# One core, two transformer layers: wide stationaries, one PSUM read per score unit, and a table of places for the jobs of the middle head pairs

## What was changed

The scores' buffer is read one time. ScalarE makes the float32 `prob` first, gives the buffer back, waits for its own write, and then makes `prob_hi` by a copy out of SBUF; GpSimd waits for that copy by a semaphore of its own.

The stationary operand of the shift's transposition is now 128 columns wide (`wide_max`, zero but for the 8 columns), and the three bias rows are now 128 rows, zero but for three. Zeroing them is two new instructions at the start.

The 42 jobs of a middle pair take their half steps from a table, `JOB_AT`, where 42 jobs meet a stretch of 80 half steps (pairs 2 to 6, five pairs). The planner now expects a unit's buffer back after half of ScalarE's time for the unit, so it hands out other buffers.

```diff
+JOB_AT = (0, 2, 3, 5, 7, 9, 11, 14, 15, 17, 19, 21, 21, 23, 25, 29, 31, 33, 33, 36, 38, 42, 44, 45, 47, 47, 48, 51, 53, 56, 58, 60, 61, 64, 66, 67, 67, 71, 73, 75, 77, 79)
...
-    at = [begin + k * (end - begin) // len(jobs) for k in range(len(jobs))]
+    if len(jobs) == len(JOB_AT) and end - begin == 2 * PAIR_UNITS:
+        at = [begin + k for k in JOB_AT]
+    else:
+        at = [begin + k * (end - begin) // len(jobs) for k in range(len(jobs))]
...
-        free[b] = clock[reader]
+        free[b] = clock[reader] - (drain // 2 if isinstance(what, Unit) else 0)
...
-        self.neg_max = at("neg_max", small + 3840, [P, 2, 2, 4], F16)
+        self.wide_max = kept.enter_context(nc.sbuf_tensor("wide_max", [P, 2, P], F16))
+        self.neg_max = [self.wide_max[:, i, 0:8].rearrange("p (a r) -> p a r", r=4) for i in range(2)]
...
-        self.bias3 = keep("bias3", [3, 6 * P], BF16)
+        self.bias3 = keep("bias3", [P, 6 * P], BF16)
...
-                pe.matmul(out[0:8, 512:512 + P], m.neg_max[:, job.group % 2, :, :].rearrange("p a r -> p (a r)"),
-                          m.ident16[:], start=True, stop=True).then_inc(ride_full, 1)
+                pe.matmul(out[:, 512:512 + P], m.wide_max[:, job.group % 2, :], m.ident16[:], start=True, stop=True)\
+                    .then_inc(ride_full, 1)
...
-            pe.matmul(out, t.bias3[:, c], t.onesb[0:3, :].unsqueeze(1).broadcast_to([3, 4, P]), start=True, stop=False)
+            pe.matmul(out, t.bias3[:, c], t.onesb[:].unsqueeze(1).broadcast_to([P, 4, P]), start=True, stop=False)
...
             act.wait_ge(full[u.buf], u.turns + 1)
-            if i >= HI_RING:
-                act.wait_ge(weighed, i - HI_RING + 1)
-            act.activation(m.prob_hi[i % HI_RING][:, 0:u.width], src, ACT.Exp, scale=EXP_SCALE)
             if i >= PROB_RING:
                 act.wait_ge(low, i - PROB_RING + 1)
             act.activation(m.prob[i % PROB_RING][:, 0:u.width], src, ACT.Exp, scale=EXP_SCALE)\
                 .then_inc(free[u.buf], 1)
+            act.wait_ge(free[u.buf], u.turns + 1)
+            if i >= HI_RING:
+                act.wait_ge(weighed, i - HI_RING + 1)
+            act.activation(m.prob_hi[i % HI_RING][:, 0:u.width], m.prob[i % PROB_RING][:, 0:u.width], ACT.Copy)\
+                .then_inc(prob_high, 1)
...
+        dve.memset(m.wide_max[:], 0.0)
...
+        pool.memset(t.bias3[:], 0.0).then_inc(t.zeroed, 1)
...
-            pool.wait_ge(free[u.buf], u.turns + 1)
+            pool.wait_ge(prob_high, i + 1)
```

More of the change, by code:

```diff
@@ L652, in attention @@
     ride_full, ride_placed = sem("ride_full"), sem("ride_placed")
-    low = sem("low")
+    prob_high, low = sem("prob_high"), sem("low")
     weighed = sem("weighed")
@@ L758, in turn_shift @@
             pe.wait_ge(consts, 8)
-            pe.matmul(out[0:8, 0:P], m.neg_max[:, job.group % 2, :, :].rearrange("p a r -> p (a r)"), m.ident16[:],
-                      start=True, stop=True).then_inc(full[job.buf], 1)
+            pe.matmul(out[:, 0:P], m.wide_max[:, job.group % 2, :], m.ident16[:], start=True, stop=True).then_inc(full[job.buf], 1)
         def run(job):
@@ L843, in project @@
                 pe.wait_ge(t.bias_ready, 48)
-                pe.matmul(out, t.onesb[0:3, :], t.bias3[:, FF:FF + D].unsqueeze(1).broadcast_to([3, 4, D]),
+                pe.matmul(out, t.onesb[:], t.bias3[:, FF:FF + D].unsqueeze(1).broadcast_to([P, 4, D]),
                           start=True, stop=False, skip_group_check=True)
@@ L889, in down @@
                 start("down", g)
-                pe.matmul(out, t.onesb[0:3, :], t.bias3[:, FF + D:FF + 2 * D].unsqueeze(1).broadcast_to([3, 4, D]),
+                pe.matmul(out, t.onesb[:], t.bias3[:, FF + D:FF + 2 * D].unsqueeze(1).broadcast_to([P, 4, D]),
                           start=True, stop=False, skip_group_check=True)
@@ L1209, in maxima @@
                 dve.wait_ge(free[job.buf], job.turns + 1)
-                dve.tensor_reduce(m.neg_max[:, g % 2, :, :], m.part_max[:, g % 2, :, :, 0:g + 1], AX, ALU.max,
+                dve.tensor_reduce(m.neg_max[g % 2], m.part_max[:, g % 2, :, :, 0:g + 1], AX, ALU.max,
                                   negate=True).then_inc(neg_max_ready, 1)
@@ L1502, in gpsimd @@
         pool.memset(t.onesb[:], 1.0).then_inc(t.zeroed, 1)
+        pool.memset(t.bias3[:], 0.0).then_inc(t.zeroed, 1)
         pool.iota(t.iota[:], [[1, EXPERTS]], base=0, channel_multiplier=0, allow_small_or_imprecise_dtypes=True)\
             .then_inc(t.zeroed, 1)
-        pool.wait_ge(t.zeroed, 4)
+        pool.wait_ge(t.zeroed, 5)
         pool.affine_select(out=t.tri[:], in_=t.onesb[:], compare_op=ALU.is_ge, fill=0.0, base=0, pattern=[[1, P]],
                            channel_multiplier=-1).then_inc(t.zeroed, 1)
-        pool.wait_ge(t.zeroed, 5)
+        pool.wait_ge(t.zeroed, 6)
         pool.memset(t.root[:], float(ROOT_BITS + 2 ** 22)).then_inc(t.zeroed, 1)
         pool.memset(t.eps[:], EPS).then_inc(t.zeroed, 1)
-        pool.wait_ge(t.zeroed, 7)
+        pool.wait_ge(t.zeroed, 8)
         def make_low(u):
             i = u.index
-            pool.wait_ge(free[u.buf], u.turns + 1)
+            pool.wait_ge(prob_high, i + 1)
             if i >= LOW_RING:
@@ L1606, in load_early @@
             sp.dma_start(t.wg[:], ins["L1_ffn_Wg"]).then_inc(t.early, 16)
-            sp.wait_ge(t.zeroed, 5)
+            sp.wait_ge(t.zeroed, 6)
             clear_rows(sp, t)
@@ L2000, in scalar @@
     def scalar(act):
-        act.wait_ge(t.zeroed, 7)
+        act.wait_ge(t.zeroed, 8)
         act.activation(t.spare[:], t.eps[:], ACT.Sqrt)
```

## What the kernel has to compute

```python
q, k, v = x @ Wq, x @ Wk, x @ Wv              # 16 heads of 64
attn = softmax(q @ k.T / 8 + causal)          # 2048 x 2048 for each head
out  = (attn @ v) @ Wo + bo
ffn0 = relu(x @ q(W1).T + b1) @ q(W2).T + b2  # q: ternary weights, d_ff = 512
attn1: 16 heads of 4, quantised weights and activations
ffn1:  top-1 of 16 experts, at most 128 tokens each, 128 -> 512 -> 128, times the gate
```

## Where the time went without the edit

| | |
|---|---|
| three runs, us | 883.08, 891.82, 892.15 |
| span of the profiled execution, us | 880.1 |
| median of the runs less that span, us | 11.7 |
| TensorE matmul busy | 788.2 us, 90% |
| TensorE weight load busy | 513.6 us, 58% |
| VectorE busy | 621.2 us, 71% |
| ScalarE busy | 637.6 us, 72% |
| GpSimd busy | 640.8 us, 73% |
| mean granted TensorE clock | 0.949 of 2.4 GHz |

### One profiled run, no edit

One profiled execution on the slowest core, in us unless ns is written; L12 is line 12 of the kernel. 1 busy time (PEld: TensorE's weight loads), 2 busy tenths in 40 slices (PEclk: granted clock), 3 DMA queues, 4 the chain that ended last, 5 costly groups with the idle time before them and its releaser, 6 DMA issues.

```text
span 880.1 us, 26131 instructions
## 1 busy us (share of the span) xinstructions
PE 788.2 (90%) x10839; PEld 513.6 (58%) x10839; DVE 621.2 (71%) x1445; ACT 637.6 (72%) x902; POOL 640.8 (73%) x401
## 2 busy tenths in 40 slices
PE   5788999999999999999999999999998997877386
PEld 2345555556656665666665666666666764564286
DVE  5697767776677676677767766776678375776586
ACT  4456777878888888888888888888887795422255
POOL 5365777887888888888888888889988786333324
PEclk9799999999999999999999999999999998776578
DMA  6232043232113211412041214122341100250072
GB/s 184 50 49 50 20 103 66 56 74 44 37 45 89 41 32 38 103 26 50 20 103 27 50 26 98 27 49 59 77 115 20 21 14 2 75 191 12 23 226 87
DMA packets 86912, 54.53 MB, mean 62 GB/s; under 512 B 39796, under 2 KB 83192, under 8 KB 86662
## 3 DMA queue, kind: packets, MB, share of 16 engines
q1 hardware_dynamic: 85046, 49.79, 24.5%
q10 hardware_dynamic: 720, 1.57, 0.6%
q0 software_dynamic: 1024, 1.45, 0.5%
HBM read 15.47 MB, written 4.23 MB: 22 GB/s over the span
## 4 chain that ended last, share of the span: by engine, by line
PE 62%; DVE 22%; ACT 9%; issue 5%; DMA 1%; DVEq 0%; POOLq 0%; ACTq 0%
PE psum L788 12%; PE psum L791 10%; DVE part_max L1205 9%; PE psum L743 7%; PE psum L814 6%; PE psum L818 5%; PE psum L816 5%; ACT prob L1064 3%; ACT prob_hi L1061 3%; PE psum L711 2%; DVE turned L1253 1%; PE psum L713 1%; PE psum L712 1%; PE psum L751 1%; DVE values L1197 1%
## 5 line engine op out<-in xcount | busy, mean ns | idle before, releaser
L1519 POOL TENSOR_TENSOR prob_lo<-prob,prob_hi 128x1024 f16<-128x1024 f32 (+1 forms) x320 | 582.3, 1840 | 149.5 <-ACT prob L1064 114.0
L1205 DVE TENSOR_REDUCE part_max<-psum 128x2 f32<-128x1024 f32 (+1 forms) x320 | 334.0, 1060 | 90.5 <-PE psum L743 67.9
L1061 ACT ACTIVATE prob_hi<-psum 128x1024 f16<-128x1024 f32 (+1 forms) x320 | 289.5, 905 | 131.2 <-PE psum L791 126.9
L1064 ACT ACTIVATE prob<-psum 128x1024 f32<-128x1024 f32 (+1 forms) x320 | 289.7, 905 | 0.0
L788 PE MATMUL psum<-high 128*128 128x512 f16 (+3 forms) x640 | 224.6, 351 | 21.2 <-DVE part_max L1205 10.3
L814 PE MATMUL psum<-values,prob_hi 128*128 128x65 f16 x2176 | 232.6, 193 | 0.1
L818 PE MATMUL psum<-values,prob_lo 128*128 128x65 f16 x2176 | 230.8, 194 | 0.0
L816 PE MATMUL psum<-values,prob_hi 128*128 128x64 f16 x2176 | 230.8, 192 | 0.0
L814 PEld LDWEIGHTS psum<-values,prob_hi 128*128 128x128 f16 x2176 | 199.5, 98 | 36.4 <-issue 15.6
L791 PE MATMUL psum<-mixed 65*128 65x512 f16 (+3 forms) x640 | 220.4, 349 | 0.0
L816 PEld LDWEIGHTS psum<-values,prob_hi 128*128 128x128 f16 x2176 | 200.5, 97 | 14.3 <-issue 0.3
(11 more groups left out here) (221 smaller groups left out, 935.3 us busy)
## 6 DMA issues: line engine op xcount, KB each, us to landing
high<-kq SPq DMA_DIRECT2D x128, 128.0 KB
mixed<-kq SPq DMA_DIRECT2D x64, 128.0 KB
ew<-in_L_ffn_W SPq DMA_DIRECT2D x32, 256.0 KB, 4.9
expert_rows<-zero SPq DMA_DIRECT2D x1, 1040.0 KB, 7.7
xe<-expert_rows SPq DMA_DIRECT2D x4, 260.0 KB, 4.4
prob<-in_L_attn_x SPq DMA_DIRECT2D x4, 256.0 KB, 4.4
mixed<-shift SPq DMA_DIRECT2D x64, 1.0 KB
eb<-in_L_ffn_b SPq DMA_DIRECT2D x1, 1024.0 KB, 4.6
```

Of the source, the lines that this page charges most:

```text
L1061: act.activation(m.prob_hi[i % HI_RING][:, 0:u.width], src, ACT.Exp, scale=EXP_SCALE)
L1064: act.activation(m.prob[i % PROB_RING][:, 0:u.width], src, ACT.Exp, scale=EXP_SCALE)\
L1205: last = dve.tensor_reduce(m.part_max[:, g % 2, :, r, c:c + 1], src[:, :, col:col + width], AX, ALU.max)
L1519: pool.tensor_tensor(m.prob_lo[i % LOW_RING][:, c], m.prob[i % PROB_RING][:, c], m.prob_hi[i % HI_RING][:, c], ALU.subtract).then_inc(low, 1)
```

## Expected

TensorE was taken to bound the loop of units, with ScalarE and GpSimd at 84 and 85%. Terms of 21.5 us off the 880.1 us span leave 858.6; with 11.7 around it, 870.3, predicted as 870, range 857 to 885.

## Measured

New time over old: 0.9585, so faster.

The changed kernel takes 849.95 us (median of four runs, 848.24 to 852.44), the kernel before 891.57 (883.08 to 892.15). The ratio is 0.9585, 95% interval 0.9526 to 0.9643: 4% faster. The forecast was 870, with 857 to 885 as its range: right in direction, too small in size. Timed again beside the experiments, in five sets on four chips, the kernel before had medians of 883.65, 883.14, 879.84, 885.19 and 883.47 us over 19, 19, 7, 6 and 11 runs. Beside the 883.47 the changed kernel had 850.66 us, ratio 0.9605 (0.9555 to 0.9655).

A forecast was written before the change was run, and what follows sets the result against it.

The forecast's parts named there:

- The level: Whole kernel: 11.7 us added around the span, taking the profiled run as the middle one, median 891.82 us.
- Wide transpositions: Riding transpositions on TensorE: 0.18 us saved for each of 28 riders, 0.72 us a pair, 5.0 us in all.
- The table: Places of jobs in a pair: three joined pairs of `max` jobs save 0.6 us a pair, bounds -1 and 0.6.
- The waits: TensorE's waits for buffers VectorE holds: the earlier release saves 1.3 of 3.2 us for each pair.
- No wait in the rows names ScalarE: Argument for the rival that only the shapes count and buffer waits stay or move: 883 or 880 us, chance 0.22.
- ScalarE, +7.2 us a pair: Own wait and copy on ScalarE: 0.18 us more a unit, 40 times, 71.55 becoming 78.8 us a pair.
- ScalarE did not become the bound: Rival: ScalarE's wait for its own write in each of 320 units makes it the bound, 904 us; chance 0.06.
- Biases: 24 bias matmuls: 1.4 us before 720 us, 2.2 us in the half-clock tail; sum 3.5, bounds 1.4 and 5.
- GpSimd, nothing: GpSimd gets each unit 0.18 us later, with 72.5 of 82.7 us busy a pair; no cost taken.
- Outside the five pairs: Rest of the kernel: eight riders 1.4 us, own transpositions 0.5 us, buffer waits 3 us.

The follow-up runs named there:

- e1: Kernel before with only the shift's transposition made 128 columns wide: 883.09 us, ratio 0.9958 to before; pair 84.96 us.
- e4: Kernel after without its wide shapes (transpositions and biases narrow; one read, planner and table kept): 862.24 us, ratio 0.9739 to before; pair 82.22 us.
- e9: Kernel after with even places, keeping only the table's three joined pairs of maximum jobs: 862.55 us, ratio 0.9798 to before; pair 84.31 us.
- e3: Kernel before with only the table of places added: 878.19 us, ratio 0.9891 to before; pair 84.22 us.
- e6: Kernel after without the table, so even places: 867.38 us, ratio 0.9824 to before; pair 84.64 us.
- e13: Kernel after with even places but for six jobs behind the last kq and around the v jobs: 852.45 us, ratio 0.9639 to before; pair 82.45 us.
- e2: Kernel before with only the one read by ScalarE, places and planner unchanged: 882.87 us, ratio 0.999 to before; pair 85.97 us.
- e8: Kernel before with only the biases made 128 rows wide: 877.22 us, ratio 0.9913 to before; span 873.2 us.
- e15: Kernel after, unchanged, timed again on one chip beside two further variants: 850.66 us, ratio 0.9605 to before.
- e17: Kernel after with the table scaled to pairs 1 and 7 and filler matmuls ahead of six long waits: 850.64 us, ratio 0.9607 to before.

## Looking back

### Why the prediction was too small, step by step

The forecast missed the median by 20.3 us: 9.6 from the level, 8.3 from the gain in span (29.8 against 21.5), and 2.4 because the profiled execution of after, 852.44 us, lies above the median of its runs. The 8.3 are 6.9 more than forecast in the five pairs and 3.8 more behind the last unit, less 2.5 in the rest.

**The level.** "11.7 us around it", if the profiled run is the middle one: wrong, and the largest single miss. The runs with their spans listed have 1.7 to 2.2 us around the span (1.7 to 1.9 for the kernel before), so the profiled execution took about 882 us, near the 883.08 and not the 891.82. With 2.1 in place of 11.7 the same sum gives 860.7. The forecast itself noted that some us might be the clock's luck, and then took the middle run without evidence.

**Wide transpositions, 0.72 us a pair**: measured 0.59 in shapes, of which 0.40 (e1) reach the time alone and 0.57 (e4) in the finished kernel. The rule of 0.10 us for each step is right. Too high is the 0.07 us taken for the step from a rider to a 64-row job: that was part of a wait for ScalarE, so such a rider is worth 0.09 and not 0.16 us. 5 pairs make it 0.8 us too much.

**The table, 0.6 us a pair, by joined jobs**: the wrong mechanism. The joins give 0.33 (e9). The table gives 1.14 alone (e3) and 3.0 with the early release (e6), and 2.2 of these come from six places between the last `kq` and the jobs behind the `v` (e13). The forecast looked at which places coincide and passed over the places moved by 2 and 3 half steps: four of the six such places stand in one block between the last `kq` and the `v` jobs.

**The waits, 1.3 of 3.2 us**: measured 2.45 of 3.55. In the gain this is the term that was mis-sized most, worth 5.7 us over five pairs. The forecast was right that the early release alone doesn't touch waits that VectorE causes (e2: nothing gained) and that ScalarE, dearer by 0.18 us a unit, works against it. It missed that the three edits are one: without the read the planner's guess costs 3.7 us a pair (87.90 against 84.22), without the planner the read gains nothing, and without the places the waits stay at 3.5 us and name ScalarE instead of VectorE. "No wait in the rows names ScalarE" holds for PE's own waits of that window only: the weight loads waited for its second read for 1.2 us (the row at e1).

**ScalarE, +7.2 us a pair**: 0.03 us for the own wait (0.04 assumed) and 1.06 for the copy, as forecast; start to start a unit of 1024 columns takes 2.00 us (431.13 to 433.13 in the rows of after). Busy time rose by less than 7.2, from 71.55 to 76.07 us: the own wait, 1.2 us for 40 units, isn't busy time, and the rest of the difference was not traced. The rule of the Trainium skill (ScalarE: Activation LUTs, What ACT_TABLE_LOAD costs) on overlapping ACTIVATEs is borne out: 0.09 us. ScalarE did not become the bound, but it was the nearest thing to one: of PE's own waits in e6, 2.6 us, 1.6 name it and 1.0 name nothing.

**Biases, 3.5 us**: 0.20 us for each at full clock is right (0.31 and 0.32 became 0.22 and 0.22). Behind the last unit 2.2 were forecast, 6.6 (e8) and 6.0 (after) came. The missing part goes with TensorE's clock (table at e8): the forecast priced the bursts at the half clock that it found and did not ask whether the change would alter it. TensorEngine Tiling of the Trainium skill, Key Properties, says that changing the tiling mode drains the engine. The traces have 0.10 us at each change, in either direction, which fits; that it is a drain no run shows.

**GpSimd, nothing**: right. Its 1024-column operation is as long as before, and TensorE's weight loads wait for it for 0.6 us in a pair.

**Outside the five pairs, 4.9 us and 1.4 of the biases'**: 3.8 measured (2.2 + 1.6), so 2.5 too much. The 3 us for waits there had no row of their own. The 1.6 is uncertain: with e15's trace it would be 3.8.

### What to carry to other kernels

Where buffers are handed out by a plan made beforehand, an earlier release can be worth nothing until the plan knows of it and the work around it is placed anew; test such edits together, and expect the wait to change its name before it goes. Look for the places moved farthest in a table of places, and ask which engine's double duty lies there. Before summing, fix the level: find out which of the runs the profile belongs to.

### What the hardware showed that was not expected

With the 24 bias matmuls of 128 rows instead of 3, and nothing else changed, TensorE's granted clock was full from 736 to 777 us instead of falling at 760 (e8); the part behind the last unit became 6.6 us shorter, and the ten traces with wide biases and the seven with narrow ones don't overlap there (112.4 to 116.7 against 118.6 to 121.8 us). But a full clock is worth only what TensorE holds up: fillers raised it from 0.76 to 0.90 over the last 77 to 79 us for 2 us there, and the whole kernel got no faster (e17). An 8-column or 64-row matmul among 128-row ones costs 0.10 us going in and again going out at full clock, so 66 changes still cost 6.6 us of an 81.65 us pair.
